# The k and v of cross-attention made in the self-attention stage, and loads of q, k and v each released by its own buffer

## Chip, cores and metric

One core of one Trainium2 chip. The metric is the device time of one execution of the whole program, in microseconds.

## Reference

The program computes a layer of self-attention with relative positions, a layer of causal cross-attention and a slot-based mixture of experts, all in float32. What the change touches is this (x1 is the output of self-attention and its norms, 8 batches of 512 tokens, 512 wide; ctx is an input of the program):

```python
# self-attention: 16 heads of 32
scores = (q @ k.T + rel_q + rel_k) / sqrt(32)       # rel: each row of q (k) with its own shifted table
h = softmax(scores) @ v                             # per head, then @ Wo + bo, residual, two layer norms
# cross-attention: 16 heads of 64
q = einsum('bnd,hdk->bhnk', x1, Wq) + bq
k = einsum('bnd,hdk->bhnk', ctx_1024, Wk) + bk      # needs only ctx_1024 and the weights
v = einsum('bnd,hdv->bhnv', ctx_1024, Wv) + bv      # needs only ctx_1024 and the weights
scores = where(causal, q @ k.T / sqrt(64), -inf)
out = softmax(scores) @ v                           # then @ Wo + bo, residual, layer norm
```

## The kernel before

The program is a row of stages with a barrier between them: self-attention, its norm, cross-attention, the next norm with the slots' attention, the experts, and slots to tokens. Self-attention works on 32 quads (four heads of one batch), each in 16 ticks of one head and one block of 128 queries. A quad's q and k are projected two quads ahead; the products with the tables of relative positions ("bands") are staged 13 ticks ahead by ScalarE, written to DRAM, and read back sheared, so that each row has its own shift. TensorE adds score, transposed band and so on in PSUM, VectorE adds the other band and takes the maximum, ScalarE exponentiates, GpSimd normalizes, TensorE transposes the probabilities, VectorE copies them to a_pt, and the context of the whole quad follows three ticks into the next quad. Cross-attention works on 64 pairs (two heads of one batch); in each pair TensorE projects the next pair's q, k and v through one PSUM tile of two banks, between the scores of this pair and the transposes, which run four tiles behind. One load brings weights, x1T, ctxT and biases of a pair, once the pair two before has given up all of its buffers. On every engine instructions run in the order of the program, so a wait holds up all that stands behind it.

Of the kernel before, what the change touches and what calls it, by code (L numbers as in the profile page):

```python
# [22 lines left out]
Q_AT, K_AT, HI_AT = [5, 6, 7, 8], [10, 11, 12, 13], [9, 14]  # L23
V_AT, V_OUT_AT, LOAD_AT, CX_OUT_AT = {0: [0], 1: [1, 2], 2: [3]}, 2, 3, 4
# [10 lines left out]
def self_attention(nc, dr, sem):  # L35

# [4 lines left out]
    with ExitStack() as ctx:  # L41
# [22 lines left out]
        pt = sb("a_pt", [P, HQ, T4, S])  # L64
        v = [sb(f"a_v{i}", [P, S]) for i in range(4)]
        cx = sb("a_cx", [P, S])
        ident = sb("a_ident", [P, P])

        ps_q = ps("a_ps_q", [P, 2, 512])
        ps_k = ps("a_ps_k", [P, 2, 512])  # L70
        ps_s = [ps(f"a_ps_s{i}", [P, 512]) for i in range(2)]
        ps_t = ps("a_ps_t", [P, 512])
        ps_c = ps("a_ps_c", [P, 512])

# [7 lines left out]
        def steps(e, quad):  # L82

            for g in (-2, -1, 0):
                quad(g, g % 4)
            with e.Fori(1, QUADS - 3, 4) as g:
                for j in range(4):
                    quad(g + j, (1 + j) % 4)
            for g in range(QUADS - 3, QUADS + 1):
                quad(g, g % 4)  # L90
# [9 lines left out]
        def _(sp):  # L100
# [35 lines left out]
            def store(g):  # L136
                sp.wait_ge(sem["a_cx_out"], g + 1)
                settle()
                sp.dma_start(dr["a_ctxT"](g), cx[:, :]).then_inc(sem["a_stored"], 16)

            def quad(g, j):
                for h in range(HQ):
                    if inside(g + 1):
                        write(g + 1, (j + 1) % 4, h)
                    if h == 0 and inside(g):
                        read(g, j, HQ - 1)
                    elif h and inside(g + 1):
                        read(g + 1, (j + 1) % 4, h - 1)
                    if h == 0 and inside(g - 1):
                        store(g - 1)  # L150
# [7 lines left out]
            for i, n in enumerate(["dist_rev", "dist_fwd"]):  # L158
                sp.dma_start(pt[:, i, 0:2, :].rearrange("p a b -> p (a b)"), dr[n]).then_inc(sem["a_tables_in"], 16)
            sp.dma_start(wv[:, :, :], dr["a_wv"]).then_inc(sem["a_wv_in"], 16)  # L160
            sp.dma_start(ident[:, :], dr["ident"]).then_inc(sem["a_ident_in"], 16)
            steps(sp, quad)
            sp.wait_ge(sem["a_stored"], 16 * QUADS)

        @block.tensor
        def _(pe):
# [23 lines left out]
            def bands(g, j, i):  # L190
# [4 lines left out]
                w = 384 - P * t  # L195
                for kind, src, table, out in (("q", qs, eq, ps_q), ("k", ks, ek, ps_k)):
                    free = NT * g + i
                    if counts(free):
                        pe.wait_ge(sem[f"a_{kind}_staged"], free)
                    for n in range(2):  # L200
                        mm = pe.matmul(out[:, n, 0:WIN // 2], src[j % 2][:, h, t * P:(t + 1) * P],  # L201
                                       table[:, w + n * (WIN // 2):w + (n + 1) * (WIN // 2)], start=True, stop=True)
                    mm.then_inc(sem[f"a_{kind}_band"], 1)

            def project_qk(g, j, which, k):

                if which == 0:
                    if k == 0 and inside(g - 3):
                        pe.wait_ge(sem["a_cx_out"], g - 2)
                    elif k == 0 and counts(g):  # L210
                        pe.wait_ge(sem["a_v_out"], g)
                    if j == 0:
                        pe.wait_ge(sem[f"a_x_in{k}"], 16 * (g // 4) + 16)
                elif k == 0:
# [15 lines left out]
            def context(g, j):  # L230
                pe.wait_ge(sem["a_pt_out"], NT * g + NT)
                if inside(g + 2):
                    pe.wait_ge(sem["a_v_out"], g + 3)
                for r in range(T4):
                    for h in range(HQ):
                        mm = pe.matmul(ps_c[D * h:D * (h + 1), :], v[j][:, r * P + D * h:r * P + D * (h + 1)],
                                       pt[:, h, r, :], start=(r == 0), stop=(r == T4 - 1))
                mm.then_inc(sem["a_cx_ready"], 1)

            def quad(g, j):  # L240
                for i in range(NT):
# [8 lines left out]
                    if inside(g + 2):  # L250
                        if i in Q_AT:
                            project_qk(g + 2, (j + 2) % 4, 0, Q_AT.index(i))
                        if i in K_AT:
                            project_qk(g + 2, (j + 2) % 4, 1, K_AT.index(i))
                    if i == LAG_A and inside(g - 1):
                        context(g - 1, (j - 1) % 4)
# [13 lines left out]
        def _(act):  # L270
# [6 lines left out]
            def stage(g, j, i):  # L277
                h, t = i // T4, i % T4
                for kind, src, st in (("q", ps_q, stage_q), ("k", ps_k, stage_k)):
                    act.wait_ge(sem[f"a_{kind}_band"], NT * g + i + 1)  # L280
                    free = 16 * (2 * g + h // 2)
                    if t == 0 and counts(free):
                        act.wait_ge(sem[f"a_{kind}_written{h % 2}"], free)
                    act.activation(st[h % 2][:, t, :].rearrange("p (a n) -> p a n", a=2),  # L284
                                   src[:, :, 0:WIN // 2], ACT.Copy).then_inc(sem[f"a_{kind}_staged"], 1)
# [14 lines left out]

            def quad(g, j):
                for i in range(NT):
                    if i in HI_AT and inside(g + 2):
# [9 lines left out]
            act.wait_ge(sem["a_cols_in"], 16)  # L313
            steps(act, quad)

        @block.vector
        def _(dve):
            def tables():
# [4 lines left out]
                for i, dst in enumerate((eq, ek)):  # L323
                    x = pt[:, i, 0:2, :].rearrange("p a b -> p (a b)")
                    rest = pt[:, i, 2:4, :].rearrange("p a b -> p (a b)")
# [7 lines left out]
                    dve.tensor_scalar(pt[:, 2 + i, 0:2, :].rearrange("p a b -> p (a b)"), rest, mask, None, ALU.mult)\  # L333
                       .then_inc(sem["a_tab"], 1)
                    dve.wait_ge(sem["a_tab"], n + 4)
                    dve.tensor_tensor(rest, rest, pt[:, 2 + i, 0:2, :].rearrange("p a b -> p (a b)"), ALU.subtract)\
                       .then_inc(sem["a_tab"], 1)
# [25 lines left out]
            def v_out(g, j):  # L363
                dve.wait_ge(sem["a_v_ready"], g + 1)
                dve.tensor_copy(v[j][:, :], ps_c[:, :]).then_inc(sem["a_v_out"], 1)
# [19 lines left out]
            def pt_out(g, i):  # L385
                h, t = i // T4, i % T4
                dve.wait_ge(sem["a_turned"], NT * g + i + 1)
                if i == 0 and counts(g):
                    dve.wait_ge(sem["a_cx_ready"], g)
                dve.tensor_copy(pt[:, h, :, t * P:(t + 1) * P],  # L390
                                ps_t[:, :].rearrange("p (r n) -> p r n", r=T4)).then_inc(sem["a_pt_out"], 1)

            def cx_out(g, j):
                dve.wait_ge(sem["a_cx_ready"], g + 1)
                if counts(g):
                    dve.wait_ge(sem["a_stored"], 16 * g)
                dve.sem_inc(sem["a_dve_waited"], 1)
                dve.tensor_scalar(cx[:, :], ps_c[:, :], cols[:, j, 2:3], None, ALU.add).then_inc(sem["a_cx_out"], 1)

            def quad(g, j):  # L400
                for i in range(NT):
# [10 lines left out]
                    if i == CX_OUT_AT and inside(g - 1):  # L412
                        cx_out(g - 1, (j - 1) % 4)
# [14 lines left out]
        def _(pool):  # L428
# [26 lines left out]
            def quad(g, j):  # L455
                for i in range(NT):
# [4 lines left out]
                    for n in range(NT):  # L461
                        late = (STACK_TICKS[n] - i) // NT
                        if STACK_TICKS[n] == i + NT * late and inside(g + 2 - late):
# [8 lines left out]
                             "turned", "cx_ready", "tables", "tab", "hi", "lo", "exped", "inverse", "v_out"]  # L472
# [249 lines left out]
LAG = 4  # L722
INVERTED = [], [0], [1, 2], [3]
UNITS_AT = [0, 1, 2, 3, 5, 6]
# [4 lines left out]
def cross_attention(nc, dr, sem):  # L729

# [4 lines left out]
    with ExitStack() as ctx:  # L735
# [7 lines left out]
        cT = [sb(f"b_cT{i}", [P, K4, S]) for i in range(2)]  # L743
        w = {n: [sb(f"b_w{n}{i}", [P, K4, P]) for i in range(2)] for n in "qkv"}
        bqk = [sb(f"b_bqk{i}", [P, 2]) for i in range(2)]
        bv = [sb(f"b_bv{i}", [P, P]) for i in range(2)]
# [3 lines left out]
        sc = [sb(f"b_sc{i}", [P, S]) for i in range(NP)]  # L750
        mx = sb("b_mx", [P, NP])
        sm = sb("b_sm", [P, NP])
        inv = sb("b_inv", [P, NP])
        pt = [sb(f"b_pt{i}", [P, 2, T4, S]) for i in range(2)]
# [4 lines left out]
        ps_p = ps("b_ps_p", [P, 2, 512])  # L759
        ps_s = [ps(f"b_ps_s{i}", [P, 512]) for i in range(4)]  # L760
        ps_t = [ps(f"b_ps_t{i}", [P, 512]) for i in range(2)]

        def width(i):

            return (i // 2 + 1) * P

# [3 lines left out]
        def _(sp):  # L770
            def settle():

                sp.sem_inc(sem["b_sp_waited"], 1)

            def load(n, par, first=False):
                if not first:
                    sp.wait_ge(sem["b_v_ready"], n - 1)
                    settle()
                    sp.wait_ge(sem["b_v_out"], n - 1)
                    settle()  # L780
                    sp.wait_ge(sem["b_qk_out"], 2 * (n - 1))
# [10 lines left out]
            def store(n, par):  # L792
                sp.wait_ge(sem["b_cx_out"], n + 2)
                settle()
                sp.dma_start(dr["b_cxT"](n), cx[par][:, :]).then_inc(sem[f"b_stored{par}"], 16)

            for i in range(2):
                sp.sem_inc(sem[f"b_stored{i}"], 16)
            sp.dma_start(ident[:, :], dr["ident"]).then_inc(sem["b_const_in"], 16)
            sp.dma_start(mask[:, :], dr["mask"]).then_inc(sem["b_const_in"], 16)  # L800
            load(0, 0, first=True)
            load(1, 1, first=True)
            load(2, 0)
            load(3, 1)
            store(0, 0)
            with sp.Fori(4, PAIRS - 1, 2) as n:
# [1232 lines left out]
```

## Time and profile before

| | us |
|---|---|
| time before, median of 3 runs (4261.06 to 4273.07) | 4261.78 |
| the profiled execution | 4274.03 |
| its span | 4272.1 |
| TensorE (PE) matmul busy | 3681.4 (86%) |
| VectorE (DVE) busy | 2230.7 (52%) |
| GpSimd (POOL) busy | 1859.8 (44%) |
| ScalarE (ACT) busy | 1678.6 (39%) |
| DMA moved | 1151.74 MB, mean 270 GB/s |

Busy shares are averages over stages that differ: self-attention fills about the first 1650 us, cross-attention runs from about 1850 to 3080 us. PEclk is the granted TensorE clock as a share of full speed. "DMA share" is the mean busy share of the core's 16 DMA engines. A matmul group's mean is the length of one instruction, its busy time leaves out overlap with the one before it. A matmul of plain float32 is two PE instructions.

### The profile page before, as it was taken

The numbers are of one execution on the slowest core, as the hardware profiler recorded it, in microseconds if no ns is written. First come the engines' busy times: TensorE is split into PE (matmuls) and PEld (weight loads), VectorE is DVE, ScalarE is ACT, GpSimd is POOL, SyncE is SP. The second block draws the span as 40 slices with busy tenths as digits, with TensorE's granted clock in tenths as the row PEclk, the third lists the DMA queues.
The fourth block names the chain that finished last, engine by engine and source line by source line (L and its number), as shares of the span: only waits on it lengthen the run. The fifth ranks groups of instructions, "written<-read, shape, count | busy, mean of one in ns | idle before, by whom it ended". The sixth has DMA issues, their size and how long they took to land. (4 is left out here: it accounts for less than half of the span.)

```text
span 4272.1 us, 67667 instructions
## 1 busy us (share of the span) xinstructions
PE 3681.4 (86%) x19584; PEld 2298.4 (54%) x19584; DVE 2230.7 (52%) x6128; ACT 1678.6 (39%) x3639; POOL 1859.8 (44%) x1684
## 2 busy tenths in 40 slices
PE   6988888888888886769999999999989987788686
PEld 4766666667676674325556666655545552122244
DVE  4666676767666665773554555455523231111155
ACT  4666666666666664333333333333312110000023
POOL 3766666667676665433444444444511100000012
PEclk9999999999999998989999999999989998898798
DMA  6999999999999997455555555555355328999723
GB/s 246 399 375 391 386 385 374 386 369 386 373 388 377 385 387 295 142 176 194 180 180 175 173 172 176 179 178 180 128 183 186 107 74 350 420 421 421 290 79 118
DMA packets 544321, 1151.74 MB, mean 270 GB/s; under 512 B 34240, under 2 KB 206912, under 8 KB 494912
## 3 DMA queue, kind: packets, MB, share of 16 engines
q1 hardware_dynamic: 539520, 1141.13, 71.7%
q10 hardware_dynamic: 4032, 7.34, 0.5%
q8 instruction: 110, 1.80, 0.2%
q14 instruction: 147, 1.20, 0.1%
q0 software_dynamic: 512, 0.26, 0.0%
HBM read 745.46 MB, written 403.18 MB: 269 GB/s over the span
## 5 line engine op out<-in xcount | busy, mean ns | idle before, releaser
L433 POOL TENSOR_SCALAR a_sc<-a_sc,a_inv 128x512 f32<-128x512 f32 x512 | 818.5, 1602 | 383.1 <-DVE a_inv L383 313.1
L1004 POOL TENSOR_SCALAR b_sc<-b_sc,b_inv 128x128 f32<-128x128 f32 (+3 forms) x512 | 549.6, 1082 | 657.5 <-DVE b_inv L957 657.5
L284 ACT ACTIVATE a_stage_q<-a_ps_q 128x640 f32<-128x640 f32 x512 | 360.0, 703 | 469.8 <-PE a_ps_q L201 442.5
L962 DVE COPY b_pt<-b_ps_t 128x128 f32<-128x128 f32 (+3 forms) x512 | 250.2, 489 | 547.3 <-PE b_ps_t L863 547.3
L390 DVE COPY a_pt<-a_ps_t 128x512 f32<-128x512 f32 x512 | 353.6, 691 | 280.3 <-PE a_ps_t L187 242.3
L376 DVE CUSTOM_DVE_ANT_0 a_sc<-a_ps_s,a_rq 128x512 f32<-128x512 f32 x512 | 353.9, 691 | 197.2 <-PE a_ps_s L177 145.0
L918 ACT ACTIVATE b_sc<-b_sc,b_mx 128x128 f32<-128x128 f32 (+3 forms) x512 | 281.0, 550 | 446.7 <-DVE b_mx L951 446.7
L274 ACT ACTIVATE a_sc<-a_sc,a_mx 128x512 f32<-128x512 f32 x512 | 370.5, 724 | 77.5 <-DVE a_mx L376 75.9
L175 PE MATMUL a_ps_s<-a_ks,a_qs 128*128 128x512 f32 x512 | 261.2, 510 | 139.4 <-DMA a_rk<-band_k 103.9
L284 ACT ACTIVATE a_stage_k<-a_ps_k 128x640 f32<-128x640 f32 x512 | 359.1, 701 | 30.4 <-DMA band_k<-a_stage_k 30.4
L187 PEld LDWEIGHTS a_ps_t<-a_ident,a_sc 128*128 128x128 f32 x2048 | 249.9, 145 | 218.2 <-issue 201.2
L187 PE MATMUL a_ps_t<-a_ident,a_sc 128*128 128x128 f32 x2048 | 322.3, 281 | 39.0 <-DVE a_pt L390 31.7
L177 PE MATMUL a_ps_s<-a_ident,a_rk 128*128 128x128 f32 x2048 | 322.9, 282 | 0.0
L1521 PE MATMUL d_ps_y<-d_w,d_prod 128*8 128x512 f32 x512 | 255.7, 664 | 70.2 <-DMA d_w<-in_e_W 66.4
L177 PEld LDWEIGHTS a_ps_s<-a_ident,a_rk 128*128 128x128 f32 x2048 | 268.3, 146 | 42.5 <-issue 8.0
L201 PE MATMUL a_ps_q<-a_eq,a_qs 128*128 128x320 f32 x1024 | 287.6, 363 | 2.0 <-ACT a_stage_q L284 2.0
L834 PE MATMUL b_ps_p<-b_xT,b_wq 128*128 128x512 f32 x512 | 247.8, 607 | 38.2 <-DMA b_bv<-in_b_bv 20.5
L1582 POOL DMA_DIRECT2D y<-d_y x16 | 8.5, 534 | 581.8 <-DVE d_y L1558 581.8
L841 PE MATMUL b_ps_p<-b_wv,b_cT 128*128 128x128 f32 x2048 | 246.0, 275 | 0.0
L1158 PE MATMUL f_ps_o<-f_w,f_cT 128*128 128x512 f32 x512 | 231.4, 606 | 15.5 <-DMA d_ident<-in_ident 15.5
L841 PEld LDWEIGHTS b_ps_p<-b_wv,b_cT 128*128 128x128 f32 x2048 | 242.3, 194 | 0.5 <-issue 0.5
L201 PE MATMUL a_ps_k<-a_ek,a_ks 128*128 128x320 f32 x1024 | 242.1, 319 | 0.1
(200 smaller groups left out, 6159.5 us busy)
## 6 DMA issues: line engine op xcount, KB each, us to landing
band_q<-a_stage_q SPq DMA_DIRECT2D x128, 1280.0 KB, 9.0
band_k<-a_stage_k SPq DMA_DIRECT2D x128, 1280.0 KB, 11.6
a_rk<-band_k SPq DMA_DIRECT2D x128, 1024.0 KB, 13.9
a_rq<-band_q SPq DMA_DIRECT2D x256, 512.0 KB, 14.6
d_w<-in_e_W SPq DMA_DIRECT2D x32, 4096.0 KB, 36.9
b_xT<-x1T SPq DMA_DIRECT2D x64, 1024.0 KB, 5.7
b_cT<-in_ctxT SPq DMA_DIRECT2D x64, 1024.0 KB, 8.4
d_wg<-in_e_Wg SPq DMA_DIRECT2D x16, 4096.0 KB, 28.0
```

The lines of the kernel that those rows point to most:

```text
L175: pe.matmul(out[:, :], qs[j % 2][:, h, t * P:(t + 1) * P], ks[j % 2][:, h, :], start=True, stop=False)
L177: mm = pe.matmul(out[:, r * P:(r + 1) * P], rk[h][:, r, t * P:(t + 1) * P], ident[:, :], is_transpose=True, start=False, stop=(r == T4 - 1))
L187: mm = pe.transpose(ps_t[:, r * P:(r + 1) * P], sc[i % SC][:, r * P:(r + 1) * P], ident[:, :])
L201: mm = pe.matmul(out[:, n, 0:WIN // 2], src[j % 2][:, h, t * P:(t + 1) * P], table[:, w + n * (WIN // 2):w + (n + 1) * (WIN // 2)], start= ...
L274: act.activation(sc[n][:, :], sc[n][:, :], ACT.Exp, bias=mx[:, n:n + 1], scale=-1.0, accum_out=sm[:, n:n + 1]).then_inc(sem["a_exped"], 1)
L284: act.activation(st[h % 2][:, t, :].rearrange("p (a n) -> p a n", a=2), src[:, :, 0:WIN // 2], ACT.Copy).then_inc(sem[f"a_{kind}_staged"], 1)
L376: dve.tensor_tensor_reduce(out=sc[n][:, :], in0=ps_s[i % 2][:, :], in1=rq[rn][:, i % 2, :], scale=-SCALE_A, scalar=BIG, op0=ALU.add, op1=A ...
L390: dve.tensor_copy(pt[:, h, :, t * P:(t + 1) * P], ps_t[:, :].rearrange("p (r n) -> p r n", r=T4)).then_inc(sem["a_pt_out"], 1)
L433: pool.tensor_scalar(sc[n][:, :], sc[n][:, :], inv[:, n:n + 1], None, ALU.mult)\
L841: mm = pe.matmul(ps_p[:, 0, t * P:(t + 1) * P], cT[par][:, k, t * P:(t + 1) * P], w["v"][par][:, k, :], start=(k == 0), stop=(k == K4 - 1))
L918: act.activation(sc[i][:, 0:width(i)], sc[i][:, 0:width(i)], ACT.Exp, bias=mx[:, i:i + 1], scale=-1.0, accum_out=sm[:, i:i + 1]).then_inc( ...
L1004: pool.tensor_scalar(sc[i][:, 0:width(i)], sc[i][:, 0:width(i)], inv[:, i:i + 1], None, ALU.mult).then_inc(sem["b_normed"], 1)
```

## The change

- The projections of k and v of cross-attention move into self-attention: each quad makes k and v of two pairs from ctxT, in 16 pieces spread over its ticks, through a new PSUM bank (a_ps_o). ScalarE copies them to two staging buffers, and they go to DRAM (4 stores of 256 KB a quad). The weights of two pairs come in 512 KB loads, ctxT once a batch.
- To make room, a_pt holds two heads in place of four, and the context is computed in two halves of a quad, at ticks 11 and 3; in each, two 64-row parts of PSUM hold partial sums, which VectorE moves and adds into the buffer of v that is next to be refilled. The bands of q and k lie side by side in one PSUM tile of three banks (pieces of 384, 256, 256 and 384 columns). Projections of k go from ticks 10 to 13 to ticks 13 and 14.
- Cross-attention loads k and v, projects only q, keeps two sets of score tiles, turns pair n-1 while it scores pair n, and adds the bias of v at the end, to the context, on ScalarE. Weights are laid out contiguously for each partition. q, k and v are loaded two pairs ahead, each after its own buffer's last reader.

```diff
-Q_AT, K_AT, HI_AT = [5, 6, 7, 8], [10, 11, 12, 13], [9, 14]
-V_AT, V_OUT_AT, LOAD_AT, CX_OUT_AT = {0: [0], 1: [1, 2], 2: [3]}, 2, 3, 4
+Q_AT, K_AT, HI_AT = {5: [0], 6: [1], 7: [2], 8: [3]}, {13: [0, 1], 14: [2, 3]}, [9, 15]
+V_AT, V_OUT_AT, LOAD_AT = {0: [0], 1: [1, 2], 2: [3]}, 2, 3
+HALF = NT // 2
+CX_AT, CX_OUT_AT = [HALF + LAG_A, LAG_A], [HALF + LAG_A + 1, LAG_A + 1]
+KV_AT = [[1, 2, 3, 4, 5, 6, 7, 8, 9, 10, 11, 11, 12, 13, 14, 15], list(range(NT)), list(range(NT)),
+         [0, 1, 2, 3, 4, 4, 5, 6, 7, 7, 8, 9, 10, 10, 11, 12]]
@@ self_attention: TensorE @@
-                        mm = pe.matmul(out[:, n, 0:WIN // 2], src[j % 2][:, h, t * P:(t + 1) * P],
-                                       table[:, w + n * (WIN // 2):w + (n + 1) * (WIN // 2)], start=True, stop=True)
-                    mm.then_inc(sem[f"a_{kind}_band"], 1)
+                w, free = 384 - P * t, NT * g + i
+                rows = slice(t * P, (t + 1) * P)
+                if counts(free):
+                    pe.wait_ge(sem["a_q_staged"], free)
+                pe.matmul(ps_q[:, 0:384], qs[j % 2][:, h, rows], eq[:, w:w + 384], start=True, stop=True)
+                if counts(free):
+                    pe.wait_ge(sem["a_k_staged"], free)
+                pe.matmul(ps_q[:, 384:WIN], qs[j % 2][:, h, rows], eq[:, w + 384:w + WIN], start=True, stop=True)
+                pe.matmul(ps_k[:, 0:256], ks[j % 2][:, h, rows], ek[:, w:w + 256], start=True, stop=True)\
+                  .then_inc(sem["a_q_band"], 1)
+                pe.matmul(ps_k[:, 256:WIN], ks[j % 2][:, h, rows], ek[:, w + 256:w + WIN], start=True, stop=True)\
+                  .then_inc(sem["a_k_band"], 1)
...
                 if which == 0:
                     if k == 0 and inside(g - 3):
-                        pe.wait_ge(sem["a_cx_out"], g - 2)
+                        pe.wait_ge(sem["a_cx_out"], 2 * (g - 2))
                     elif k == 0 and counts(g):
                         pe.wait_ge(sem["a_v_out"], g)
                     if j == 0:
                         pe.wait_ge(sem[f"a_x_in{k}"], 16 * (g // 4) + 16)
+                elif k == 0 and inside(g - 2):
+                    pe.wait_ge(sem["a_cx_out"], 2 * (g - 2) + 1)
                 elif k == 0:
                     pe.wait_ge(sem["a_lo"], 2 * g + 1)
...
+            def context(g, j, half):
+
+                pe.wait_ge(sem["a_pt_out"], NT * g + HALF * (half + 1))
+                pe.wait_ge(sem["a_v_out"], g + 1)
+                if half == 0 and inside(g + 2):
+                    pe.wait_ge(sem["a_lo"], 2 * (g + 2) + 1)
+                elif half == 0:
+                    pe.wait_ge(sem["a_cx_out"], 2 * g)
+                elif inside(g + 2):
                     pe.wait_ge(sem["a_v_out"], g + 3)
-                for r in range(T4):
-                    for h in range(HQ):
-                        mm = pe.matmul(ps_c[D * h:D * (h + 1), :], v[j][:, r * P + D * h:r * P + D * (h + 1)],
-                                       pt[:, h, r, :], start=(r == 0), stop=(r == T4 - 1))
+                else:
+                    pe.wait_ge(sem["a_cx_out"], 2 * g + 1)
+                for n in range(2):
+                    for late in range(2):
+                        for hh in range(2):
+                            r, h, row = 2 * late + n, 2 * half + hh, D * (2 * late + hh)
+                            mm = pe.matmul(ps_c[row:row + D, :], v[j][:, r * P + D * h:r * P + D * (h + 1)],
+                                           pt[:, hh, r, :], start=(n == 0), stop=(n == 1))
                 mm.then_inc(sem["a_cx_ready"], 1)
+
+            def project_kv(g, j, m):
+
+                c, kind, n = m // 8, m // 4 % 2, m % 4
+                if m == 0 and j == 0:
+                    pe.wait_ge(sem["a_oc_in"], 4 * g + 16)
+                if m % 8 == 0:
+                    pe.wait_ge(sem[f"a_okv_in{c}"], 16 * g + 16)
+                if n == 0 and counts(4 * g + m // 4):
+                    pe.wait_ge(sem["a_kv_out"], 4 * g + m // 4)
+                if kind == 0:
+                    mm = pe.matmul(ps_o[:, :], okv[c][:, 0, n, :], oc[:, n, :], start=(n == 0), stop=(n == K4 - 1))
+                else:
+                    for k in range(K4):
+                        mm = pe.matmul(ps_o[:, n * P:(n + 1) * P], oc[:, k, n * P:(n + 1) * P], okv[c][:, 1, k, :],
+                                       start=(k == 0), stop=(k == K4 - 1))
+                if n == 3:
+                    mm.then_inc(sem["a_kv_ready"], 1)
 
...
@@ self_attention: sync (DMA) @@
+            def store_kv(g, n):
+
+                sp.wait_ge(sem["a_kv_out"], 4 * g + n + 1)
+                settle()
+                sp.dma_start(dr[("b_k", "b_v")[n % 2]](2 * g + n // 2), kv[n % 2][:, :])\
+                    .then_inc(sem[f"a_kv_stored{n % 2}"], 16)
 
@@ self_attention: ScalarE @@
+            def kv_out(g, j, n):
+
+                act.wait_ge(sem["a_kv_ready"], 4 * g + n + 1)
+                if counts(2 * g + n // 2):
+                    act.wait_ge(sem[f"a_kv_stored{n % 2}"], 16 * (2 * g + n // 2))
+                if n % 2 == 0:
+                    act.activation(kv[n % 2][:, :], ps_o[:, :], ACT.Identity, bias=bk[:, 2 * j + n // 2:2 * j + n // 2 + 1])\
+                       .then_inc(sem["a_kv_out"], 1)
+                else:
+                    act.activation(kv[n % 2][:, :], ps_o[:, :], ACT.Copy).then_inc(sem["a_kv_out"], 1)
+                if n == 3 and j == 3 and inside(g + 1):
+                    act.dma_start(oc[:, :, :], dr["a_oc"](g + 1)).then_inc(sem["a_oc_in"], 16)
+                if n % 2 and inside(g + 1):
+                    act.dma_start(okv[n // 2][:, :, :, :].rearrange("p a k n -> p (a k n)"),
+                                  dr["b_wkv"](2 * ((j + 1) % 4) + n // 2)).then_inc(sem[f"a_okv_in{n // 2}"], 16)
+
@@ self_attention: VectorE @@
+            def cx_out(g, j, half):
+
+                rows, others = slice(64 * half, 64 * half + 64), slice(64 - 64 * half, 128 - 64 * half)
+                moved = v[(j + 3) % 4]
+                dve.wait_ge(sem["a_cx_ready"], 2 * g + half + 1)
+                dve.tensor_copy(moved[rows, :], ps_c[others, :]).then_inc(sem["a_cx_moved"], 1)
+                dve.wait_ge(sem["a_cx_moved"], 2 * g + half + 1)
+                dve.scalar_tensor_tensor(moved[rows, :], ps_c[rows, :], cols[rows, j, 2:3], moved[rows, :],
+                                         ALU.add, ALU.add).then_inc(sem["a_cx_out"], 1)
 
@@ cross_attention: sync (DMA) @@
-            def load(n, par, first=False):
-                if not first:
-                    sp.wait_ge(sem["b_v_ready"], n - 1)
+            def load_q(n, j):
+
+                if not early(n, 2):
+                    sp.wait_ge(sem["b_q_ready"], n - 1)
                     settle()
-                    sp.wait_ge(sem["b_v_out"], n - 1)
+                s = sem[f"b_in{j % 2}"]
+                sp.dma_start(wq[j % 2][:, :, :].rearrange("p k n -> p (k n)"), dr["b_wq"](n)).then_inc(s, 16)
+                sp.dma_start(xT[j % 2][:, :, :], dr["x1T"](n)).then_inc(s, 16)
+                if not early(n, 4):
+                    sp.wait_ge(sem["b_cx_out"], n - 3)
                     settle()
-                    sp.wait_ge(sem["b_qk_out"], 2 * (n - 1))
+                sp.dma_start(cols[j][:, :], dr["b_cols"](n)).then_inc(s, 16)
+
+            def load_k(n, j):
+                if not early(n, 2):
+                    sp.wait_ge(sem["b_score"], NP * (n - 1))
                     settle()
-                s = sem[f"b_in{par}"]
-                sp.dma_start(w["q"][par][:, :, :], dr["b_wq"](n)).then_inc(s, 16)
-                sp.dma_start(xT[par][:, :, :], dr["x1T"](n)).then_inc(s, 16)
-                sp.dma_start(w["k"][par][:, :, :], dr["b_wk"](n)).then_inc(s, 16)
-                sp.dma_start(cT[par][:, :, :], dr["ctxT"](n)).then_inc(s, 16)
-                sp.dma_start(w["v"][par][:, :, :], dr["b_wv"](n)).then_inc(s, 16)
-                sp.dma_start(bqk[par][:, :], dr["b_bqk"](n)).then_inc(s, 16)
-                sp.dma_start(bv[par][:, :], dr["b_bv"](n)).then_inc(s, 16)
+            def load_v(n, j):
+                if not early(n, 2):
+                    sp.wait_ge(sem["b_cx_ready"], n - 1)
+                    settle()
+                sp.dma_start(v[j % 2][:, :, :].rearrange("p t n -> p (t n)"), dr["b_v"](n))\
+                    .then_inc(sem[f"b_v_in{j % 2}"], 16)
+
...
+            def pair(n, j):
+                if inside(n + 2):
+                    load_q(n + 2, (j + 2) % 4)
+                if not early(n, 2):
+                    store(n - 2, (j - 2) % 4)
+                if inside(n + 2):
+                    load_k(n + 2, (j + 2) % 4)
+                if inside(n + 1) and not early(n, 1):
+                    load_v(n + 1, (j + 1) % 4)
@@ cross_attention: TensorE @@
-            def context(n, par):
-
+            def context(n, j):
                 pe.wait_ge(sem["b_pt_out"], NP * n + NP)
-                if not isinstance(n, int) or n < PAIRS - 2:
-                    pe.wait_ge(sem["b_qk_out"], 2 * n + 6)
-                elif n == PAIRS - 1:
-                    pe.wait_ge(sem["b_cx_out"], n + 1)
+                pe.wait_ge(sem[f"b_v_in{j % 2}"], (n - j % 2) * 8 + 16)
+                if not early(n, 1):
+                    pe.wait_ge(sem["b_cx_out"], n)
                 for r in range(T4):
                     for h in range(2):
-                        mm = pe.matmul(ps_p[KD * h:KD * (h + 1), 1, r * P:S], v[par][:, r, KD * h:KD * (h + 1)],
-                                       pt[par][:, h, r, r * P:S], start=(r == 0), stop=(r == T4 - 1))
+                        mm = pe.matmul(ps_c[KD * h:KD * (h + 1), r * P:S], v[j % 2][:, r, KD * h:KD * (h + 1)],
+                                       pt[:, h, r, r * P:S], start=(r == 0), stop=(r == T4 - 1))
                 mm.then_inc(sem["b_cx_ready"], 1)
 
-            def pe_pair(n, par, first=False, last=False):
+            def pair(n, j):
                 for i in range(NP):
-                    if i in (0, 4):
-                        scores(n, par, i)
-                    if i == LAG and not first:
-                        context(n - 1, 1 - par)
-                    if i in UNITS_AT and not last:
-                        unit(n + 1, 1 - par, UNITS_AT.index(i))
-                    if i >= LAG:
-                        turn(n, i - LAG)
-                    elif not first:
-                        turn(n - 1, NP + i - LAG)
-
+                    if i in (0, 4) and inside(n):
+                        scores(n, j, i)
+                    if not early(n, 1):
+                        turn(n - 1, (j - 1) % 4, i)
+                    if i in Q_OF_PAIR and inside(n + 1):
+                        project_q(n + 1, (j + 1) % 4, Q_OF_PAIR.index(i))
+                if not early(n, 1):
+                    context(n - 1, (j - 1) % 4)
+
+            for k in range(K4):
+                project_q(0, 0, k)
@@ cross_attention: VectorE @@
+            def pair(n, j):
+                for half in (0, 4):
+                    if inside(n):
+                        for i in range(half, half + 4):
+                            add_max(n, j, i)
+                    for i in range(half, half + 4):
+                        if not early(n, 1):
+                            pt_out(n - 1, i)
+                        if inside(n) and i % 2:
+                            invert(n, j, i - 1)
+                            invert(n, j, i)
```

## Rows read from the trace of the kernel before

**Rows 1.** Windows: engines' busy us (instructions), PEclk, DMA share, GB/s.

```profile
...
core 0: us, PE busy (x) PEld busy (x) DVE busy (x) ACT busy (x) POOL busy (x), PEclk, DMA share, GB/s
...
400.00:1300.00 900.00, 782.54 (x5077) 618.35 (x5075) 622.09 (x1482) 586.75 (x1167) 626.17 (x565) 0.94 0.99 383
...
1900.00:2900.00 1000.00, 958.28 (x5308) 582.28 (x5309) 488.65 (x1974) 322.88 (x965) 450.07 (x421) 0.98 0.54 179
...
```

**Rows 2.** Groups by line and form, 400 to 1300 us (self-attention): busy us, mean ns.

```profile
...
L175 PE MATMUL a_ps_s<-a_ks,a_qs 128*128 128x512 f32 x283 | 144.0, 509 | 76.5 <-DMA a_rk<-band_k 53.0 <-issue 23.3
...
L225 PE MATMUL a_ps_c<-a_wv,a_xT 128*128 128x128 f32 x576 | 85.7, 305 | 0.0
...
L216 PE MATMUL a_ps_c<-a_xT,a_wk 128*128 128x512 f32 x144 | 73.5, 591 | 0.0
...
```

**Rows 3.** The same view, 1900 to 2900 us (cross-attention).

```profile
...
L841 PE MATMUL b_ps_p<-b_wv,b_cT 128*128 128x128 f32 x1707 | 205.1, 275 | 0.0
L834 PE MATMUL b_ps_p<-b_cT,b_wk 128*128 128x512 f32 x432 | 202.9, 593 | 0.0
...
```

More of the change, by code:

```diff
@@ L73, in self_attention @@
         ps_c = ps("a_ps_c", [P, 512])
+        tab = [pt[:, i // 2, 2 * (i % 2):2 * (i % 2) + 2, :].rearrange("p a b -> p (a b)") for i in range(4)]
         def counts(value):
@@ L85, in steps @@
                 quad(g, g % 4)
-            with e.Fori(1, QUADS - 3, 4) as g:
-                for j in range(4):
+            with e.Fori(1, QUADS - 7, 8) as g:
+                for j in range(8):
                     quad(g + j, (1 + j) % 4)
-            for g in range(QUADS - 3, QUADS + 1):
+            for g in range(QUADS - 7, QUADS + 1):
                 quad(g, g % 4)
@@ L250, in quad @@
                     if inside(g + 2):
[L251 to L256, printed above, removed]
+                        for k in Q_AT.get(i, []):
+                            project_qk(g + 2, (j + 2) % 4, 0, k)
+                        for k in K_AT.get(i, []):
+                            project_qk(g + 2, (j + 2) % 4, 1, k)
+                    if i == CX_AT[1] and inside(g - 1):
+                        context(g - 1, (j - 1) % 4, 1)
+                    if i == CX_AT[0] and inside(g):
+                        context(g, j, 0)
+                    if inside(g):
+                        for m in range(NT):
+                            if KV_AT[j][m] == i:
+                                project_kv(g, j, m)
                     if i >= LAG_A and inside(g):
@@ L299, in load_x @@
                     act.dma_start(xT[:, k, :], dr["xT"](g)[:, k, :]).then_inc(sem[f"a_x_in{k}"], 16)
+            def kv_out(g, j, n):
[12 more added lines that the diff above has]
+                                  dr["b_wkv"](2 * ((j + 1) % 4) + n // 2)).then_inc(sem[f"a_okv_in{n // 2}"], 16)
             def quad(g, j):
                 for i in range(NT):
+                    for n in range(4):
+                        last = KV_AT[j][4 * n + 3] + 1
+                        if last == i and inside(g):
+                            kv_out(g, j, n)
+                        last = KV_AT[(j - 1) % 4][4 * n + 3] + 1
+                        if last == i + NT and inside(g - 1):
+                            kv_out(g - 1, (j - 1) % 4, n)
                     if i in HI_AT and inside(g + 2):
@@ L742, in cross_attention @@
         xT = [sb(f"b_xT{i}", [P, K4, S]) for i in range(2)]
[L743 to L746, printed above, removed]
+        wq = [sb(f"b_wq{i}", [P, K4, P]) for i in range(2)]
+        cols = [sb(f"b_cols{i}", [P, 2]) for i in range(4)]
         qT = [sb(f"b_qT{i}", [P, S]) for i in range(2)]
@@ L749, in cross_attention @@
         v = [sb(f"b_v{i}", [P, T4, P]) for i in range(2)]
[L750 to L754, printed above, removed]
+        sc = [[sb(f"b_sc{j}{i}", [P, S]) for i in range(NP)] for j in range(2)]
+        mx, sm, inv = ([sb(f"b_{n}{j}", [P, NP]) for j in range(2)] for n in ("mx", "sm", "inv"))
+        pt = sb("b_pt", [P, 2, T4, S])
         cx = [sb(f"b_cx{i}", [P, S]) for i in range(2)]
@@ L757, in cross_attention, with steps, inside, early @@
         ident = sb("b_ident", [P, P])
-        ps_p = ps("b_ps_p", [P, 2, 512])
         ps_s = [ps(f"b_ps_s{i}", [P, 512]) for i in range(4)]
         ps_t = [ps(f"b_ps_t{i}", [P, 512]) for i in range(2)]
+        ps_q = ps("b_ps_q", [P, 512])
+        ps_c = ps("b_ps_c", [P, 512])
         def width(i):
             return (i // 2 + 1) * P
+        def steps(e, pair):
+            for n in range(4):
+                pair(n, n)
+            with e.Fori(4, PAIRS - 12, 8) as n:
+                for j in range(8):
+                    pair(n + j, j % 4)
+            for n in range(PAIRS - 12, PAIRS + 1):
+                pair(n, n % 4)
+        def inside(n):
+            return not isinstance(n, int) or 0 <= n < PAIRS
+        def early(n, k):
+            return isinstance(n, int) and n < k
         block = ctx.enter_context(nc.Block())
@@ L937, in _ @@
+            def pair(n, j):
+                for i in range(NP):
+                    if inside(n):
+                        softexp(n, j, i)
+                    if i == 3 and not early(n, 2):
+                        cx_out(n - 2, (j - 2) % 4)
+                if inside(n + 1):
+                    q_out(n + 1, (j + 1) % 4)
+            act.wait_ge(sem["b_in0"], 48)
+            q_out(0, 0)
+            steps(act, pair)
+            cx_out(PAIRS - 1, (PAIRS - 1) % 4)
         @block.vector
         def _(dve):
-            def v_out(n, par):
-                dve.wait_ge(sem["b_v_ready"], n + 1)
-                for t in range(T4):
-                    ins = dve.tensor_tensor(v[par][:, t, :], ps_p[:, 0, t * P:(t + 1) * P], bv[par][:, :], ALU.add)
-                ins.then_inc(sem["b_v_out"], 1)
@@ L1012 @@
[L1012 to L1013 removed]
+                pool.tensor_scalar(sc[j % 2][i][:, 0:width(i)], sc[j % 2][i][:, 0:width(i)], inv[j % 2][:, i:i + 1],
+                                   None, ALU.mult).then_inc(sem["b_normed"], 1)
+            with pool.Fori(0, PAIRS, 2) as n:
+                for j in range(2):
+                    for i in range(NP):
+                        norm(n + j, j, i)
```

290 lines of the change are left out of this document (113 added, 177 removed).

## The prediction

> Two stages change. Self-attention runs 32 quads: 283 score matmuls at 16 a quad are 17.7 quads in 900 us, 50.9 us each [rows 1, 2]. There PE is busy 87% at a clock of 0.94, while the DMA engines are busy 99% at 383 GB/s [rows 1]. Cross-attention runs 64 pairs: 1707 pieces at 32 a pair are 53.3 pairs, 18.7 us each, and it is bound by PE, busy 96% [rows 1, 3].
>
> Removed from a pair: the k and v projections, 202.9 and 205.1 us of the 958.3. What is left is 550.3 us, 10.3 us a pair [rows 1, 3]. POOL needs 8.4 us and DVE under 9.2, and the loads get larger runs, so PE should still bound it. With some waits where turns follow VectorE's copies I take 11.8 us a pair, which saves 6.9 x 64 = 442 us.
>
> Added to a quad: the same work for two pairs. At this stage's clock it is 4.1 us for a k and 4.8 us for a v [rows 2], 17.7 us for both pairs; at the clock of the cross stage 15.3 us [rows 3]. PE's 44.2 us become 58 to 62. DMA gets 2.36 MB on top of 19.5, which at 383 GB/s is 6.2 us: 57.1 us, close under PE [rows 1]. The new work fills PE's 6.7 us of idle time and should lift the clock, but two resources that are both nearly full will wait for each other. I take 61 us a quad: 10.1 x 32 = 323 us more. Further VectorE work (the context moved in two halves) is off the path, since DVE is 69% busy [rows 1]. First loads: about 5 us.
>
> Sum: 4262 + 323 + 5 - 442 = 4148; taking the likelier side of both margins, 4135 us.
>
> The strongest way to the slower side: if the full DMA engines delay the band reads so that almost nothing overlaps, a quad takes 67 us (+515) and a pair, stalled on its buffers, 14 us (-301), and the kernel ends at 4480 us.
>
> Predicted 4135 us, range 4055 to 4225; faster 0.9, within 0.3% 0.03, slower 0.07.

## The result, and the profile after

The kernel after takes 4100.61 us (median of 4 runs, 4093.85 to 4107.05) beside 4263.24 us before: a ratio of 0.9614, 95% interval 0.9592 to 0.9636. The forecast of 4135 us lies 34 us above it.

Windows of after in the stretches that answer to [rows 1]; the columns are the same.

```profile
...
core 0: us, PE busy (x) PEld busy (x) DVE busy (x) ACT busy (x) POOL busy (x), PEclk, DMA share, GB/s
...
400.00:1300.00 900.00, 867.68 (x5657) 669.78 (x5657) 567.83 (x1336) 549.50 (x1075) 545.86 (x491) 0.98 0.98 374
1300.00:1600.00 300.00, 295.00 (x1944) 227.28 (x1943) 196.62 (x461) 187.69 (x369) 187.77 (x171) 1.00 1.01 382
...
2150.00:2750.00 600.00, 546.81 (x2911) 268.86 (x2909) 372.26 (x1554) 286.54 (x874) 415.27 (x390) 1.00 0.53 170
...
```

In self-attention PE went from 87% to 96 to 98% busy and its clock from 0.94 to 0.98 to 1.00, with the DMA engines as busy as before. In cross-attention PE is 91% busy. Before, it was more than the 96% of [rows 1], whose stretch begins before the stage's first matmul; well inside the stage it was 98%:

```profile
...
2300.00:2600.00 300.00, 295.28 (x1653) 180.38 (x1653) 150.88 (x614) 97.78 (x297) 143.28 (x133) 1.00 0.53 175
...
```

Groups by line and form of after, 400 to 1300 us, which answer to [rows 2], in this order: the v and the k of cross-attention (both new here), the score, and the v and k of self-attention.

```profile
...
L297 PE MATMUL a_ps_o<-a_okv,a_oc 128*128 128x128 f32 x984 | 129.5, 276 | 0.7 <-ACT a_kv L374 0.7
L294 PE MATMUL a_ps_o<-a_oc,a_okv 128*128 128x512 f32 x246 | 128.8, 611 | 0.0
...
L204 PE MATMUL a_ps_s<-a_ks,a_qs 128*128 128x512 f32 x245 | 118.5, 484 | 12.5 <-issue 12.5
...
L259 PE MATMUL a_ps_c<-a_wv,a_xT 128*128 128x128 f32 x512 | 66.6, 279 | 0.0
...
L250 PE MATMUL a_ps_c<-a_xT,a_wk 128*128 128x512 f32 x128 | 60.1, 592 | 0.0
...
```

Groups of cross-attention, 2150 to 2750 us; the two groups of [rows 3] are gone from it.

```profile
...
L942 PE MATMUL b_ps_q<-b_xT,b_wq 128*128 128x512 f32 x390 | 199.6, 594 | 0.0
L964 PE MATMUL b_ps_t<-b_ident,b_sc 128*128 128x128 f32 x977 | 156.0, 282 | 49.3 <-DVE b_pt L1049 49.3
...
```

Where the time went is read best from one instruction that stands once in each quad and once in each pair: ScalarE's copy of q out of PSUM. The line says when the first and the last of them start. Before:

```profile
...
L292 ACT ACTIVATE a_hi_q<-a_ps_c,a_cols x32: 668/687/691, 35.6 to 1576.1; 128x512 fp32r<-128x512 f32 x32
...
```

```profile
...
L908 ACT ACTIVATE b_qT<-b_ps_p,b_bqk x64: 687/688/689, 1936.5 to 3071.9; 128x512 f32<-128x512 f32 x64
...
```

After:

```profile
...
L359 ACT ACTIVATE a_hi_q<-a_ps_c,a_cols x32: 681/687/694, 34.5 to 1776.5; 128x512 fp32r<-128x512 f32 x32
...
```

```profile
...
L1000 ACT ACTIVATE b_qT<-b_ps_q,b_cols x64: 667/687/689, 2138.7 to 2909.2; 128x512 f32<-128x512 f32 x64
...
```

The two kernels side by side:

| stretch | before, us | after, us | difference |
|---|---|---|---|
| start to first q of self-attention | 35.6 | 34.5 | -1.1 |
| 31 quads | 1540.5 (49.7 each) | 1742.0 (56.2 each) | +201.5 |
| to first q of cross-attention | 360.4 | 362.2 | +1.8 |
| 63 pairs | 1135.4 (18.02 each) | 770.5 (12.23 each) | -364.9 |
| to the end of the span | 1200.2 | 1196.2 | -4.0 |
| span | 4272.1 | 4105.4 | -166.7 |

### The profile page after: what moved, and what is told of

It reads as the page before. It is cut to its first block and busy times, and to the rows that moved or that the text cites. A ratio compares the mean times of both kernels' runs of the same rounds, so it can differ in the third digit from the quotient of the medians.

```text
span 4105.4 us, 66864 instructions
## 1 busy us (share of the span) xinstructions
PE 3635.0 (89%) x19584; PEld 2224.6 (54%) x19584; DVE 2191.8 (53%) x5904; ACT 1757.0 (43%) x3767; POOL 1858.8 (45%) x1684
## 5 line engine op out<-in xcount | busy, mean ns | idle before, releaser
L352 ACT ACTIVATE a_stage_q<-a_ps_b 128x640 f32<-128x640 f32 x512 | 360.6, 704 | 589.3 <-PE a_ps_b L232 554.4
L1036 DVE CUSTOM_DVE_ANT_0 b_sc<-b_ps_s,b_mask 128x128 f32<-128x128 f32 (+3 forms) x512 | 230.9, 489 | 242.4 <-PE b_ps_s L956 234.8
L352 ACT ACTIVATE a_stage_k<-a_ps_b 128x640 f32<-128x640 f32 x512 | 357.8, 699 | 0.0
L206 PE MATMUL a_ps_s<-a_ident,a_rk 128*128 128x128 f32 x2048 | 307.5, 273 | 0.0
L297 PEld LDWEIGHTS a_ps_o<-a_okv,a_oc 128*128 128x128 f32 x2048 | 262.9, 191 | 77.2 <-issue 72.3
L964 PEld LDWEIGHTS b_ps_t<-b_ident,b_sc 128*128 128x128 f32 x1280 | 138.1, 141 | 268.8 <-issue 190.5
L942 PE MATMUL b_ps_q<-b_xT,b_wq 128*128 128x512 f32 x512 | 263.8, 599 | 13.4 <-DMA b_cols<-in_b_cols 13.4
L1049 DVE COPY b_pt<-b_ps_t 128x128 f32<-128x128 f32 (+3 forms) x512 | 232.7, 486 | 74.8 <-PE b_ps_t L964 74.8
L297 PE MATMUL a_ps_o<-a_okv,a_oc 128*128 128x128 f32 x2048 | 269.5, 276 | 1.9 <-ACT a_kv L374 1.8
L294 PE MATMUL a_ps_o<-a_oc,a_okv 128*128 128x512 f32 x512 | 266.6, 607 | 0.4 <-ACT a_kv L377 0.4
## 6 DMA issues: line engine op xcount, KB each, us to landing
band_k<-a_stage_k SPq DMA_DIRECT2D x128, 1280.0 KB, 10.1
a_rk<-band_k SPq DMA_DIRECT2D x128, 1024.0 KB, 12.8
```

What stands on the lines that cost most here:

```text
L206: mm = pe.matmul(out[:, r * P:(r + 1) * P], rk[h][:, r, t * P:(t + 1) * P], ident[:, :], is_transpose=True, start=False, stop=(r == T4 - 1))
L294: mm = pe.matmul(ps_o[:, :], okv[c][:, 0, n, :], oc[:, n, :], start=(n == 0), stop=(n == K4 - 1))
L297: mm = pe.matmul(ps_o[:, n * P:(n + 1) * P], oc[:, k, n * P:(n + 1) * P], okv[c][:, 1, k, :], start=(k == 0), stop=(k == K4 - 1))
L352: act.activation(st[h % 2][:, t, :], src, ACT.Copy).then_inc(sem[f"a_{kind}_staged"], 1)
L942: mm = pe.matmul(ps_q[:, :], wq[j % 2][:, k, :], xT[j % 2][:, k, :], start=(k == 0), stop=(k == K4 - 1))
```

## Experiments

The questions: what sets the length of a quad before and after (PE's work, the bytes of the DMA queues, or the waits between engines); and whether the pair became shorter because its work left or because it was scheduled anew. Three kernels split the work that was moved into self-attention, one undoes the longer unrolled loop, two take cross-attention apart. Each was run once, the one with the loop four times. The parts that an edit leaves alone agree with the kernel after: the 63 pairs take 770.4 to 771.9 us in the four kernels that change self-attention, the 31 quads 1739.7 and 1742.6 us in the two that change cross-attention.

### Neither matmuls nor DMA of k and v in self-attention

```diff
             def project_kv(g, j, m):
-                if kind == 0:
-                    mm = pe.matmul(ps_o[:, :], okv[c][:, 0, n, :], oc[:, n, :], ...)
-                else:
-                    for k in range(K4):
-                        mm = pe.matmul(ps_o[:, n * P:(n + 1) * P], oc[:, k, ...], okv[c][:, 1, k, :], ...)
+                mm = pe.transpose(ps_o[:, n * P:(n + 1) * P], oc[:, n, 0:P], ident[:, :])
...
-                        store_kv(g, h)                      # and the reloads of oc and okv
...
-        "b_k": lambda q: kv2[0][q], "b_v": lambda q: kv2[1][q],
+        "b_k": lambda q: ctx1[q // 2], "b_v": lambda q: ctx1[q // 2],
```

> The kernel after, with neither the matmuls of k and v (one transpose in place of each of the 16 pieces of a quad) nor their DMA (no stores of k and v, weights and ctxT loaded once) in self-attention; cross-attention reads other data of the same size and layout. Read from the first to the last copy of q (32 quads, 31 intervals): before 1540.5 us, after 1742.0 us. Theory (before, the DMA engines set the quad): with the bytes of before the quad falls back to about 50 to 51 us and the stretch to 1530 to 1590 us, DMA share 0.98 or more while PE idles over 10%. Rival (before, the chain of waits between the engines set the quad, which the new order of the context and of the bands has loosened): under 1480 us.

Measured 3854.12 us; 1503.1 us for the 31 quads, 48.5 each. The copies of q:

```profile
...
L349 ACT ACTIVATE a_hi_q<-a_ps_c,a_cols x32: 685/689/697, 34.0 to 1537.1; 128x512 fp32r<-128x512 f32 x32
...
```

Windows of the same kernel:

```profile
...
700.00:1000.00 300.00, 270.94 (x1817) 208.75 (x1814) 219.40 (x521) 212.42 (x419) 213.00 (x191) 0.99 1.00 388
1100.00:1400.00 300.00, 272.88 (x1844) 209.55 (x1837) 222.95 (x523) 214.70 (x424) 216.34 (x195) 1.00 1.01 395
...
```

The number lies between the two expectations, under the first by 27 us. What it keeps of the first theory: the DMA engines have a busy share of 1.00 to 1.01 while PE idles 9 to 10%, and move 388 to 395 GB/s instead of 383. That the bytes set this quad is not shown by this run alone, as PE waits longer for VectorE's copies than for DMA here; the next run tests it. The granted clock is 0.99 to 1.00 already, without any matmul of k and v. All the rest of the new arrangement together (context in halves, bands side by side, the longer loop) is worth 37 us.

### Only the DMA of k and v

The edit is the first hunk above alone: all new loads and stores, 16 transposes in place of the matmuls.

> The kernel after with all the new loads and stores of self-attention, but one transpose in place of each of the 16 pieces of the k and v projections of a quad. After has 1742.0 us from the first to the last copy of q. If DMA bounds the quad of after as it did that of before, the 12% more bytes alone give 1700 to 1745 us, PE busy 85% or less. If PE alone bounds it and the DMA engines had room, 1540 to 1620 us.

Measured 4030.57 us; 31 quads in 1663.9 us, 53.7 each. Its copies of q, then its windows:

```profile
...
L354 ACT ACTIVATE a_hi_q<-a_ps_c,a_cols x32: 667/687/697, 34.8 to 1698.7; 128x512 fp32r<-128x512 f32 x32
...
```

```profile
...
700.00:1000.00 300.00, 251.00 (x1638) 192.41 (x1636) 200.57 (x469) 192.95 (x381) 192.85 (x173) 0.97 1.01 397
1100.00:1400.00 300.00, 250.85 (x1629) 191.99 (x1630) 198.07 (x469) 192.19 (x378) 191.25 (x171) 0.97 1.02 402
...
```

Again between the two: the bytes alone lengthen the quad by 5.2 us (48.5 to 53.7, or 11%, about as the bytes grow), at 397 to 402 GB/s with PE idle 16%. So the bytes bind while PE has this idle time, yet their own limit stays 2.5 us under the 56.2 us of the kernel after.

### Only the matmuls of k and v

The edit is the second and third hunk: all matmuls, but no stores and no reloads.

> The kernel after with all the matmuls of k and v in self-attention, but no stores of k and v, and their weights and ctxT loaded once; cross-attention reads other data of the same size and layout. If PE bounds the quad of after: 1690 to 1742 us from the first to the last copy of q, PE busy 97% or more, DMA share about 0.9. If the bytes set it: 1540 to 1620 us.

Measured 4090.61 us; 31 quads in 1737.3 us, 56.0 each.

```profile
...
L354 ACT ACTIVATE a_hi_q<-a_ps_c,a_cols x32: 681/687/694, 34.6 to 1771.9; 128x512 fp32r<-128x512 f32 x32
...
```

```profile
...
700.00:1000.00 300.00, 294.58 (x1945) 228.43 (x1944) 194.60 (x458) 188.04 (x370) 186.77 (x168) 1.00 0.91 339
1100.00:1400.00 300.00, 295.87 (x1952) 229.03 (x1945) 194.08 (x456) 188.70 (x371) 184.85 (x165) 1.00 0.93 347
...
```

As PE's theory has it: without any of the new DMA, and with the DMA share down to 0.91 to 0.93, the quads are 4.7 us shorter in sum, most of it in the two quads with a jump of the loop. PE's work sets the quad of after. The four corners are a maximum, not a sum: 48.5 with neither, +5.2 for the bytes, +7.5 for the matmuls, +7.7 for both.

### Self-attention's loop unrolled over four quads again

```diff
-            with e.Fori(1, QUADS - 7, 8) as g:
-                for j in range(8):
+            with e.Fori(1, QUADS - 3, 4) as g:
+                for j in range(4):
                     quad(g + j, (1 + j) % 4)
-            for g in range(QUADS - 7, QUADS + 1):
+            for g in range(QUADS - 3, QUADS + 1):
```

> The kernel after with the loop of self-attention unrolled over 4 quads as before, in place of 8: 6 jumps back instead of 2. In the trace of after a quad with a jump takes 69.9 us beside 56.8 of the others, in that of before 52.0 beside 50.9. If after is bound by PE, whose stalls at a jump nothing hides: 4 x 13 = 52 us more, 4153 us. If it is bound by DMA, as before was: 4 to 10 us more, 4105 to 4111 us.

Measured 4149.85 us (4 runs, 4144.4 to 4151.83), a ratio to before of 0.9713 (0.9696 to 0.9730) where after has 0.9614 (0.9592 to 0.9636). Its 31 quads take 1785.9 us, 43.9 us more than after, 11.0 us for each of the four jumps put back:

```profile
...
L359 ACT ACTIVATE a_hi_q<-a_ps_c,a_cols x32: 685/687/692, 34.9 to 1820.8; 128x512 fp32r<-128x512 f32 x32
...
```

That is what a PE-bound quad expects, a little less than forecast. In after, the copies of q stand 56.8 us apart in a quad without a jump and 69.9 and 69.8 us in the two with one, of which one lies between these copies:

```profile
...
1025.23 0.69 ACT L359 ACTIVATE a_hi_q<-a_ps_c,a_cols 128x512 fp32r<-128x512 f32 x1
...
1095.00 0.69 ACT L359 ACTIVATE a_hi_q<-a_ps_c,a_cols 128x512 fp32r<-128x512 f32 x1
...
```

The timeline of PE in between (start, length, instructions; in brackets the idle time before them):

```profile
...
1055.51 0.79 PE L204 MATMUL a_ps_s<-a_ks,a_qs 128*128 128x512 f32 x1 [6.12 <-issue]
1056.10 1.05 PE L206 MATMUL a_ps_s<-a_ident,a_rk 128*128 128x128 f32 x4
...
1061.11 0.58 PE L232 MATMUL a_ps_b<-a_ek,a_ks 128*128 128x256 f32 x1 [3.42 <-issue]
...
1066.01 0.60 PE L206 MATMUL a_ps_s<-a_ident,a_rk 128*128 128x128 f32 x4
...
```

PE stands still for 6.12 and 3.42 us, and the four transposes of a_rk then take 1.05 us where they take 0.60 us ten us later: the clock has fallen. Windows of 4 us of the same place:

```profile
...
1052.00:1056.00 4.00, 0.49 (x1) 0.41 (x2) 0.00 (x0) 0.60 (x1) 0.43 (x1) 0.50 0.94 344
1056.00:1060.00 4.00, 1.69 (x7) 1.18 (x5) 2.68 (x6) 0.00 (x0) 1.47 (x1) 0.50 1.01 361
1060.00:1064.00 4.00, 2.89 (x11) 2.74 (x12) 0.00 (x0) 2.00 (x4) 1.41 (x3) 0.50 0.17 58
1064.00:1068.00 4.00, 4.00 (x24) 2.93 (x23) 1.78 (x5) 0.95 (x2) 0.14 (x1) 0.82 0.00 0
1068.00:1072.00 4.00, 4.00 (x30) 3.40 (x29) 1.56 (x5) 1.66 (x5) 2.13 (x2) 1.00 0.00 0
...
```

Before has the first of these two stalls (5.7 to 6.2 us), yet its quad with a jump takes 52.1 us where the others take 50.9 (medians). There the DMA engines work on through it:

```profile
...
724.00:728.00 4.00, 0.00 (x0) 0.00 (x0) 0.71 (x1) 1.31 (x3) 2.52 (x3) 0.77 1.09 396
728.00:732.00 4.00, 2.74 (x11) 2.56 (x12) 1.39 (x4) 0.52 (x1) 0.00 (x0) 0.50 1.01 423
...
```

That the DMA engines set the quad does not make a jump free, though. In the kernel with neither matmuls nor DMA of k and v the two quads with a jump take 54.8 and 54.6 us where the others take 49.2: 5.5 us each, for a stall of 5.7 to 5.9 us. What differs is how long PE waits at this place in a quad without a jump, namely for the read of band k. Waits of PE from 400 to 1300 us (total us, times, longest), before and then in that kernel:

```profile
...
PE a_ps_s L175 <- DMA a_rk<-band_k: 53.0, 19, 4.1
...
```

```profile
...
PE a_ps_s L200 <- DMA a_rk<-band_k: 18.7, 21, 1.6
...
PE a_ps_s L200 <- issue: 11.5, 2, 5.9
...
```

Before, the stall mostly takes the place of a wait of 3 to 4 us. Four jumps at 5.5 us would be 22 us, still half of the 43.9 us measured with the old unrolling. The second stall, of 3.42 us above, is 1.9 to 3.4 us long in the five kernels with the matmuls of k and v in self-attention, and does not occur in the three without them:

```profile
...
PE a_ps_b L232 <- issue: 6.2, 2, 3.4
...
```

### The matmuls of k and v put back into cross-attention

```diff
+            def more(n, j, i):      # i = 0, 1: 2 x 512 columns; i = 2, 3: 8 x 128 columns, into ps_q
+                for k in (2 * (i % 2), 2 * (i % 2) + 1):
+                    if i < 2:
+                        pe.matmul(ps_q[:, :], wq[j % 2][:, k, :], xT[j % 2][:, k, :], ...)
+                    else:
+                        for c in range(K4):
+                            pe.matmul(ps_q[:, k * P:(k + 1) * P], xT[j % 2][:, c, ...], wq[j % 2][:, c, :], ...)
...
+                    if i < 4 and inside(n + 1):
+                        more(n + 1, (j + 1) % 4, i)
-Q_OF_PAIR = [1, 2, 5, 7]
+Q_OF_PAIR = [4, 5, 6, 7]
```

> The kernel after with as many matmuls as the projections of k and v put back into each pair of cross-attention (on the data of q, results overwritten by q's projection), all else as after. Copies of q stand 18.02 us apart before (63 intervals, 1135.4 us) and 12.23 us after (770.5 us). Theory (the pair's gain is the PE time taken out): 17.5 to 18.3 us a pair, 4435 to 4485 us in all. Rival (the new schedule, with two sets of score tiles and separate loads, gains by itself): 17 us or less.

Measured 4463.84 us; 63 pairs in 1130.8 us, 17.95 each, as the first theory has it and within 0.1 us of the pair before. Most pairs take 17.8 us; the five in which the loop of 8 pairs jumps back take 19.4 to 21.5 us, as PE waits 1.5 to 1.9 us on "issue" there. The window is followed by four of these waits, from 2300 to 2900 us (total us, times, longest):

```profile
...
L1013 ACT ACTIVATE b_qT<-b_ps_q,b_cols x64: 687/687/687, 2140.3 to 3271.1; 128x512 f32<-128x512 f32 x64
...
```

```profile
...
2300.00:2600.00 300.00, 296.56 (x1665) 179.50 (x1664) 130.58 (x534) 98.81 (x301) 139.66 (x132) 1.00 0.39 120
...
```

```profile
...
PE b_ps_s L966 <- issue: 6.6, 4, 1.9
...
```

### The old schedule of cross-attention, without the projections of k and v

```diff
-        sc = [[sb(f"b_sc{j}{i}", [P, S]) for i in range(NP)] for j in range(2)]
-        pt = sb("b_pt", [P, 2, T4, S])
+        sc = [sb(f"b_sc{i}", [P, S]) for i in range(NP)]
+        pt = [sb(f"b_pt{i}", [P, 2, T4, S]) for i in range(2)]
...
             def pair(n, j):                                 # TensorE
-                    if not early(n, 1):
-                        turn(n - 1, (j - 1) % 4, i)
+                    if i == LAG and not early(n, 1):
+                        context(n - 1, (j - 1) % 4)
+                    if i >= LAG and inside(n):
+                        turn(n, i - LAG)
+                    elif i < LAG and not early(n, 1):
+                        turn(n - 1, NP + i - LAG)
```

The pieces of q's projection, its copy and the copy of the context stay with TensorE's and ScalarE's order of after as far as the old schedule allows it.

> The kernel after with the schedule of before in cross-attention: one set of score tiles, transposes four tiles behind the scores, the context in mid pair and two a_pt-like tiles, but k and v loaded and only q projected, with the loads of after. Theory (the removed projections are the gain, whatever the schedule): 12.0 to 12.8 us a pair, 4085 to 4140 us in all. Rival (without the filling work the old schedule waits for the chain of scores, exp, norm and transposes, and only the second set of tiles lets the removal pay): 14 us a pair or more, over 4200 us.

Measured 4098.47 us; 63 pairs in 767.3 us, 12.18 each. The second set of score tiles and the new order give nothing that this run can show.

```profile
...
L1006 ACT ACTIVATE b_qT<-b_ps_q,b_cols x64: 687/687/689, 2135.5 to 2902.8; 128x512 f32<-128x512 f32 x64
...
```

What PE waited for in 300 us of cross-attention (total us, times, longest), in this kernel and then in after:

```profile
...
PE b_ps_s L960 <- ACT b_qT L1006: 21.9, 24, 1.0
PE b_ps_t L968 <- DVE b_pt L1054: 7.6, 21, 1.3
...
```

```profile
...
PE b_ps_t L964 <- DVE b_pt L1049: 24.7, 48, 0.8
...
```

The old order waits for ScalarE's copy of q, the new one for VectorE's copies out of b_ps_t: with smaller waits 31 us and 25 us in 300, so PE's work sets the pair in both.

## Why the prediction was right, and where its terms were off

The main cause, first. The same TensorE work, the projections of k and v of one pair of heads, cost 5.7 us in cross-attention and costs 3.9 us in self-attention. In cross-attention PE was 98% busy and nothing else bound the pair: with the same number of matmuls put back there, the pair took 17.95 us instead of 12.23, 360 us over 63 pairs. In self-attention the DMA engines set the quad before, and PE idled 13%: in the kernel after without matmuls and DMA of k and v a quad takes 48.5 us with PE idle 9% and the DMA engines at a busy share of 1.00, and 12% more bytes alone (the loads and stores of k and v without their matmuls) make it 5.2 us, or 11%, longer; with matmuls and DMA it takes 56.2 us, 7.7 us for two pairs, 239 us over 31 quads. 360 less 239 is 121 us of gain. Another 37 us come from the rest of the new self-attention (49.7 us a quad before beside 48.5 us without the work of k and v), 5 us from the rest of the new cross-attention, and 3 us lie elsewhere: 166.7 us of the two spans.

- **That cross-attention is bound by PE and gains by losing work: right.** Forecast 442 us, measured 365 us. The term was mis-sized in two ways. The pair of before was counted from 1707 matmul instructions in the 1000 us from 1900 us as 18.7 us; but the first copy of q starts only at 1936.5 us: the stretch began before the stage did, and from first to last a pair takes 18.02 us. And the removed work was read as 7.65 us of busy time from its two groups. The whole stage shows 6.6 us (17.75 us busy a pair with the work put back, 11.15 us without), because consecutive matmuls overlap and a group's time leaves out only the overlap within the group: the PE groups of that stage add up to 1104 us where PE was busy 958.3 us. Of these 6.6 us, 0.9 us fill time in which PE waits once the work is gone. The pair after was forecast at 11.8 us and is 12.23 us.
- **That self-attention has idle PE time that takes up part of the added work: right, and more than forecast.** Forecast 10.1 us a quad (323 us), measured 6.5 us (201.5 us). The same overcount put the added work at 15.3 to 17.7 us a quad, and PE's busy time at 58 to 62 us (44.2 plus these two are 59.5 to 61.9). PE's busy time rose by 11.1 us from the kernel without k and v to the kernel after (44.7 to 55.8 us of a quad without a jump), and the 16 transposes that stand in for the work there are about 1.4 us more, an estimate from 0.36 us between the starts of two groups of matmuls with four transposes in the first.
- **That a full PE and full DMA engines would wait for each other: wrong.** The forecast took 61 us out of its 58 to 62 us for this, so at most 3 us a quad. With all the DMA of k and v taken out, the quad is 56.0 us instead of 56.2 us. The DMA engines alone would need 53.7 us (all bytes, no matmuls), 2.5 us less than PE, and this was enough for PE to run 98% busy. The forecast had 57.1 us for them, at 383 GB/s; with the added bytes they moved 397 to 402 GB/s.
- **That the new work lifts the clock: the clock rose, but mostly not by that work.** Before, windows of 25 us come to alternate between granted clocks of 0.86 and 1.00 in step with the waits of each quad; after, from 85 us on, all of them show 1.00 except around two jumps of the loop. But the kernel after without matmuls and DMA of k and v has 0.99 to 1.00 as well, beside 0.94 before: there PE's wait for the read of band k, from 400 to 1300 us, is at most 1.6 us long, where before it is up to 4.1 us. With the bytes alone the clock is 0.97; only against that do the new matmuls give something. Two of the windows of before:

```profile
...
800.00:825.00 25.00, 24.07 (x147) 18.49 (x145) 20.38 (x50) 20.88 (x43) 20.63 (x19) 1.00 1.03 392
825.00:850.00 25.00, 19.70 (x139) 15.90 (x138) 14.08 (x32) 11.35 (x24) 14.33 (x14) 0.86 1.02 398
...
```

  By the Trainium skill ("TensorE: Matmul & The Clock Gate", section "Part 1: The HAM clock gate") the array drops to half rate when it has idled and comes back when it is kept busy. The trace agrees: after a stall of 6.12 us in the kernel after, at a granted clock of 0.50, the four matmuls that add the transposed band take 1.05 us, and 0.60 us ten us later at 1.00.
- **Left out altogether: the loop.** The change also unrolls self-attention over 8 quads instead of 4, so that the engines jump back 2 times instead of 6. Before, a jump was nearly free, 52.1 us a quad beside 50.9 us: PE stood still for 5.7 us, but in the other quads it waited about 3 to 4 us at the same place for the read of band k, and the DMA engines worked on. In the quads after, bound by PE, a jump costs 13 us, 69.9 beside 56.8 us: PE stands still for 6.1 us and once more for 3.4 us (a second stall that only the kernels with the new matmuls have), and runs at half clock until shortly after. In the kernel without matmuls and DMA of k and v it costs 5.5 us. With the old unrolling the kernel takes 4149.85 us instead of 4100.61 us (a ratio to before of 0.9713 instead of 0.9614), and the 31 quads 43.9 us more.
- **That the total came near is in part luck.** The cost of self-attention was forecast 121 us too large and the gain of cross-attention 77 us too large, and the two errors stand against each other; the loop alone, which the forecast did not name, is 44 us of the first.
- **Not a cause: the new schedule of cross-attention.** Two sets of score tiles and transposes that lag a whole pair take 12.23 us a pair, and one set and a lag of four tiles, 12.18 us, with k and v loaded in both. Separate loads were kept in both, and so were loops of 8 pairs in place of 2; what these give by themselves was not tried. With the matmuls of k and v put back, all that is new in cross-attention together gives 5 us over 63 pairs.

The slower outcome named in the forecast, in which the full DMA engines delay the band reads so that nothing overlaps, did not come: the reads of band k landed 12.8 us after issue (median), and 13.9 us in the kernel before.

## What to carry to other kernels

Work that needs nothing from the stage it stands in is cheapest in a stage that another resource bounds: measure that stage with neither, with only the bytes, with only the arithmetic and with both, since here the larger of the two set it, not their sum. Size such a move by the change of a whole stage's busy time for one repetition, with repetitions timed from the first to the last start of one instruction that stands once in each; the busy time of single matmul groups counts overlap twice, and a stretch that begins before the stage does makes the repetition too long. When a stage turns from DMA-bound to TensorE-bound, stalls that fell into waits before begin to count, so look at the jumps of its loop again.

## What the runs showed of the hardware

- A jump back over the long loop body of self-attention stops TensorE, VectorE and ScalarE. At the second jump of the kernel after, PE waits 6.12 and 3.42 us on "issue" (VectorE and ScalarE wait up to 5.9 and 5.5 us at a jump), and it runs at half clock (granted 0.50) until about 1065 us; the DMA engines run dry some us later, 0.17, 0.00 and 0.00 of their time in the windows from 1060 to 1072 us; the quad is 13 us longer. The Trainium skill ("Runtime: NRT & Kernel Launch", section "Instruction fetch mechanics") says that a taken branch whose target lies outside what is held must fetch it by DMA first. The stalls at each jump back agree in place; that the fetch is their cause was not tested. In cross-attention, whose loops are shorter, no wait of PE on "issue" is listed in the steady part before or after; with the matmuls of k and v put back there, a jump stops PE for 1.5 to 1.9 us and the pair takes 19.4 to 21.5 us instead of 17.8.
- The DMA engines moved 383 GB/s at a busy share of 0.99 in the quads before, 388 to 395 GB/s in those with the same bytes in the new arrangement, and 397 to 402 GB/s at 1.01 to 1.02 with the loads and stores of k and v added. A share near 1.00 thus did not say that the rate could not rise: from before to the kernel with the bytes alone it rose by up to 5%.
